# Adding up a tile's 22 terms in four pieces of 32 columns in place of two of 64

**Profiler page.** One profiled execution on the slowest core, in us unless ns is written; L12 is line 12 of the kernel. 1 busy time (PEld: TensorE's weight loads), 2 busy tenths in 40 slices (PEclk: granted clock), 3 DMA queues, 4 the chain that ended last, 5 costly groups with the idle time before them and its releaser, 6 DMA issues. The chain is left out here.

```text
span 1369.8 us, 25759 instructions
## 1 busy us (share of the span) xinstructions
PE 1270.4 (93%) x5752; PEld 1005.4 (73%) x5752; DVE 1125.2 (82%) x2774; ACT 1065.2 (78%) x3043; POOL 860.3 (63%) x747
## 2 busy tenths in 40 slices
PE   0169999999999999999999999999999999999999
PEld 0047778887778877787778778787778778887753
DVE  2059989899997999799997989789997999899930
ACT  1138888789887898788887898788887899789831
POOL 7638858775787658774786758774787645454000
PEclk9999999999999999999999999999999999999999
DMA  7133213211321213211321113211321212211000
GB/s 245 22 89 79 60 48 78 63 48 35 83 68 45 52 46 82 57 47 30 88 63 47 49 48 78 59 48 31 85 64 46 54 47 76 58 48 31 16 1 0
DMA packets 75153, 79.21 MB, mean 58 GB/s; under 512 B 37715, under 2 KB 43987, under 8 KB 74462
## 3 DMA queue, kind: packets, MB, share of 16 engines
q1 hardware_dynamic: 65046, 75.48, 19.6%
q0 software_dynamic: 9984, 2.58, 2.2%
HBM read 11.52 MB, written 0.00 MB: 8 GB/s over the span
## 5 line engine op out<-in xcount | busy, mean ns | idle before, releaser
L466 ACT ACTIVATE terms<-ps_t,x_t 128x128 f32<-128x128 f32 x2560 | 870.6, 557 | 138.6 <-PE ps_t L699 74.9
L575 DVE SCALAR_TENSOR_TENSOR dve_sum<-ps_t,x_t,dve_sum 128x128 f32<-128x128 f32 x1920 | 548.5, 344 | 83.6 <-PE ps_t L699 79.1
L697 PE MATMUL ps_t<-w_hi,x_hi 128*128 128x512 f32 (+1 forms) x1280 | 529.1, 413 | 16.0 <-DVE terms L575 7.2
L698 PE MATMUL ps_t<-w_lo,x_hi 128*128 128x512 f32 (+1 forms) x1280 | 499.6, 390 | 0.0
L699 PE MATMUL ps_t<-w_hi,x_lo 128*128 128x512 f32 (+1 forms) x1280 | 499.1, 390 | 0.0
L248 POOL TENSOR_TENSOR z_lo<-z,z_hi 117x512 fp32r<-117x512 f32 x216 | 280.9, 1301 | 297.1 <-ACT z_hi L430 295.2
L550 DVE TENSOR_REDUCE x<-terms 128x64 f32<-128x1408 f32 x256 | 412.0, 1610 | 0.0
L357 POOL DMA_INDIRECT emb<-in_tbl,ids_cur x312 | 306.5, 983 | 76.1 <-issue 53.3
L697 PEld LDWEIGHTS ps_t<-w_hi,x_hi 128*128 128x128 f32 x1280 | 241.8, 189 | 85.5 <-DVE terms L575 22.2
L237 POOL TENSOR_TENSOR z<-x_shifted,x_copies 117x512 f32<-117x512 f32 x215 | 279.5, 1300 | 32.6 <-DMA x_shifted<-x 31.5
L699 PEld LDWEIGHTS ps_t<-w_hi,x_lo 128*128 128x128 f32 x1280 | 241.3, 189 | 52.0
(11 more groups left out here) (54 smaller groups left out, 517.6 us busy)
## 6 DMA issues: line engine op xcount, KB each, us to landing
x_shifted<-x SPq DMA_DIRECT2D x672, 78.0 KB
x_copies<-x SPq DMA_DIRECT2D x96, 78.0 KB
emb<-in_tbl,ids_cur POOLq DMA_INDIRECT x312
x_diag<-x_t SPq DMA_DIRECT2D x256, 9.8 KB
y_sb<-in_w SPq DMA_DIRECT2D x1, 2496.0 KB, 13.3
w_sb<-in_w SPq DMA_DIRECT2D x1, 2496.0 KB, 19.1
x<-x SPq DMA_DIRECT2D x8, 312.0 KB
x_diag<-in_mask SPq DMA_DIRECT2D x8, 160.0 KB, 2.8
```

The lines of the kernel that those rows point to most:

```text
L466: ins = act.activation(terms[:, s % 2, :, JB * n + x], ps_t[(BANKS * s + q) % T_RING][:, H * x:H * (x + 1)], ACT.Copy, scale=x0_t[:, s, j: ...
L575: dve.scalar_tensor_tensor(to, t_j, x0_t[:, s, j:j + 1], b1_sb[:, :] if n == 0 else mine, ALU.mult, ALU.add).then_inc(dve_steps, 1)
L697: pe.matmul(ps, x1_hi[:, cols], w1_hi[:, js], start=True, stop=False)
L698: pe.matmul(ps, x1_hi[:, cols], w1_lo[:, js], start=False, stop=False)
```

**Old kernel.**

- time, median of 3 (lowest, highest): 1372.21 us (1371.4, 1372.45)
- profiled execution: its time, its span: 1371.61 us, 1369.8 us
- TensorE busy: 1270.4 us, 93%
- VectorE busy: 1125.2 us, 82%
- ScalarE busy: 1065.2 us, 78%
- GpSimd busy: 860.3 us, 63%
- the sums of terms (L550), VectorE: 412.0 us, 256 of 1610 ns
- ScalarE's scalings (L466): 870.6 us, 2560 of 557 ns

**Task.**

```
e  = stack(tbl_f[ids[:, f]])                       # B=1024, F=39, D=16
Xi = X0 = e
for W, b in ((W0, b0), (W1, b1), (W2, b2)):        # H=128
    Xi = einsum('hjk,bjd,bkd->bhd', W.reshape(H, 39, -1), X0, Xi) + b
    res.append(Xi.sum(axis=2))
h = concatenate(res + [dense_ctx], axis=1)
h = relu(h @ W_top1 + b_top1); h = relu(h @ W_top2 + b_top2); y = h @ W_top3
```

**Patch.** The 22 terms of a tile are added up in four pieces of 32 output columns, behind banks 1, 3, 5 and 7 of the following tile, in place of two pieces of 64 columns behind banks 3 and 7. `JOIN_COLS`, and the counts that ScalarE and TensorE wait for, follow from it. Nothing else changes.

```diff
-JOIN_AT = (3, 7)
+JOIN_AT = (1, 3, 5, 7)
 JOINS = len(JOIN_AT)
 JOIN_COLS = H // JOINS
```

**Effect.** New time over old: 1.0017, so close to no change.

| | before | changed |
|---|---|---|
| time, median of 12 runs each (lowest, highest) | 1372.56 us (1371.4, 1373.58) | 1374.57 us (1373.09, 1377.2) |
| ratio, 95% interval | | 1.0017 (1.0009 to 1.0024) |
| profiled execution: time, span | 1371.61, 1369.8 us | 1374.62, 1372.8 us |
| TensorE, VectorE busy | 1270.4, 1125.2 us | 1273.4, 1135.7 us |
| sums of terms (L550) | 412.0 us, 256 of 1610 ns | 447.6 us, 512 of 875 ns |

The change costs 2.0 us (1.2 to 3.3 us by the interval). The forecast was 4 us of gain.

A forecast was written before the change was run, and what follows sets the result against it. TensorE was taken as the bound, so only its 11.4 us of waits on VectorE could be won; some half, less in tiles with the low part of x1, gave about 4 us of gain: 1368.5 us, range 1363 to 1375.

The forecast's parts named there:

- both gaps are filled: bank 9 comes 0.54 - 0.2 = 0.3 us earlier: Pieces behind banks 1 and 5 fill VectorE's idle time, so bank 9 comes 0.3 us earlier, against a 0.28 us mean wait.
- The two gaps of 0.27 us: VectorE has nothing to do for 0.27 us before bank 3 and again before bank 7 of a tile.
- the gain would be less in tiles that carry the low part of x1: VectorE has no gap to fill there, so the expected half of 11.4 us shrinks to about 4 us.
- the 24 waits: TensorE's waits for bank 9, a tile's last bank, between 100 and 1300 us: 6.8 us, mean 0.28 us.
- The 4.6 us for other VectorE banks: TensorE's waits for VectorE banks other than a tile's last, between 100 and 1300 us, counted as winnable: 4.6 us.
- the 11.4 us that could be won: All TensorE waits that VectorE causes between 100 and 1300 us, 6.8 plus 4.6 us; some half expected to vanish.
- The cost of the split: Each split sum costs VectorE about 0.1 us more, a tile about 0.2 us, 128 tiles 26 us; off the path.
- 130 us of slack on average: VectorE's spare time over the kernel, roughly 130 us, said to absorb the 26 us of added sums.
- The feared wait for ScalarE: The piece behind bank 1 at times waits for late ScalarE; part of the slower case, about 1379 us; slower had chance 0.17.
- Its other half: Without gaps in VectorE, two extra fixed costs delay releases; same slower case, 0.05 us a tile, about 1379 us; slower: 0.17.

**Why the forecast of a gain was wrong.**

**What sets the time.** The kernel is bound by TensorE almost everywhere, and by VectorE at the ends of most chunks, in the first tile behind each turn of the loop over blocks, and in the last block. At a chunk's end the path runs from TensorE's last matmul of bank 5, through VectorE's bank 5, low part of x1, feature sum, bank 7, 64 columns of sums and bank 9, to the bank of TensorE that takes the slot of bank 9. In the blocks two to seven, at 18 chunk ends, this path took 6.39 to 6.41 us before, and 6.45 to 6.48 us after the change at 16 of them (the other two hold a wait of some 2 us of another kind, told below); at three more in the first block it went from 6.46 to about 6.53 us. A block's first chunk end takes 8.16 us in both kernels, bound by TensorE's own products. The order in which the pieces stand inside this path is indifferent: with the piece behind bank 5 moved behind the low part of x1, the path stayed 6.46 us and the kernel 0.18% slower than before.

**The main cause of the 2.0 us lost** is that a sum in two pieces takes VectorE 0.05 to 0.06 us longer than in one, where VectorE is the path. Two sums of 704 elements hold it for 1.58 us and one of 1408 for 1.53 us. Some 21 chunk ends at 0.06 us are 1.3 us. Behind each of the five turns of the loop VectorE works without a gap from its first operation of the block to the end of bank 9, with the whole join in between: 8.25 us before and 8.36 us after, and the matmul of TensorE that waits for this bank starts 8.30 and 8.42 us after VectorE's start; these are 0.6 us more. In the last block, where nothing is prepared any more, VectorE is the limit in nearly every tile (busy for 36.00 of 36.00 us from 1276 us on); a tile takes 8.15 us in place of 8.03 us there (from one of ScalarE's stores of y to the next), but an earlier chunk end of that block is shorter by 0.25 us, so that the block as a whole takes 0.04 us longer in the changed kernel and 0.23 us in the one with the piece behind the low part of x1. Together these are 1.9 to 2.1 us, of 2.0 us measured. With the sums split and left at their old places the kernel lost the same 2.0 us (ratio 1.0013, 1.0004 to 1.0023), so the splitting is shown to be the cause, and moving the pieces to where the change has them made no difference that could be measured.

**Two other explanations fall by the traces.** The trace of the changed kernel has two late starts of TensorE, 4.5 us together, and could seem to lose its time there; but the kernel with the piece behind the low part of x1 has none in its trace and is as slow, and a late start is mostly made up (last section). And the granted clock of TensorE reads 0.50, its lower level, in the changed kernel from 64.8 to 95.4 us, where the row of the kernel before reads 1.00; but TensorE was busy in that stretch for 15.95 and 15.86 us, the first matmuls of the first tile take 0.63 us in both, against 0.39 us later, and the tiles begin at 91.99 and 92.09 us. So TensorE ran alike in both there, whatever the row of the kernel before says, and the clock reads 1.00 afterwards in both.

**The step that failed: "both gaps are filled: bank 9 comes 0.54 - 0.2 = 0.3 us earlier".** The two gaps of 0.27 us were read in a tile in the middle of a chunk, and the gain was booked on the waits for bank 9, which lie in the tile at the chunk's end. The gaps were in fact filled, and VectorE was early in the tile at the chunk's end too. But it arrived at bank 5, which TensorE had not made: in the changed kernel VectorE stands idle there for 0.28 or 0.29 us at 23 chunk ends, where it had stood idle at none of these before. Time won ahead of a point at which the engine waits for the bottleneck is lost at that point. The forecast said in passing that the gain would be less in tiles that carry the low part of x1; in fact 17 of the 24 waits (3.6 of 6.8 us) stood behind those tiles, and the gain there was nil. Of the others, five (2.3 us) stood behind the first tile after a turn of the loop and two in the last block, where VectorE has no gap to fill. The 4.6 us for other VectorE banks, which the forecast also counted into the 11.4 us that could be won, are five waits for bank 1, one behind each turn of the loop, where VectorE itself starts late: filling gaps doesn't touch them.

**The waits that it counted did vanish, and were not worth anything.** TensorE's 24 waits for the last bank, 6.8 us, are gone. In their place came waits of 0.28 us at the chunk's start, for the low part of x1, and short ones for other banks. A wait that ends with the same chain of work only changes its name when the chain is reordered. Whoever sees only the new wait takes it for the cause. It isn't: with the piece moved behind the low part of x1 this wait was gone, and the kernel was as slow (1373.65 us, where the kernel before took 1371.6 us).

**The cost of the split was set against slack.** It was put at 0.1 us, from a straight line between a sum and an operation of another kind, and is 0.05 to 0.06 us: the new sum takes 0.87 us and its follower starts 0.79 us after it. But this cost, half as large as forecast, was taken to be free: 0.2 us a tile was set against 130 us of slack on average, and the path at a chunk's end has none. That term, put at nothing, is the measured loss as far as it could be traced.

The Trainium skill, "VectorE: DVE Perf Modes", in the section on the TRN2 errata, gives 58 cycles plus one for each element at 0.96 GHz for an operation from SBUF to SBUF without a faster mode. As an estimate from it, 762 cycles are 0.79 us and 1466 are 1.53 us. The trace agrees from start to start, 0.79 and 1.53 us; the durations that it records are longer, 0.875 and 1.610 us.

**The feared wait for ScalarE** behind bank 1, the forecast's way to a slower kernel, didn't come: the sums waited 0.0 us. Its other half, that the extra fixed costs delay the releases, is what happened, but at 26 places and in the last block and not in every tile: 2.0 us, where the forecast's price for it, 0.05 us a tile, gave about 1379 us.

**What would have been right.** The sums cost time where they stand between bank 5 and bank 9 of a chunk's last tile. With the third piece ahead of bank 5 the path at a chunk's end lost a piece and fell to 6.08 us, and the kernel took 1369.08 us where the one before took 1371.6 us (ratio 0.9983, 0.9974 to 0.9992). In the changed kernel VectorE was 0.37 us early for bank 5 (0.79 us after the start of the piece ahead of it is 660.77 us, and it started at 661.14 us), and that is the time which this order uses: the path is 0.38 us shorter.

**What to carry to other kernels.**

Before a wait is booked as a gain, follow it back to the last point at which the engine that it waits for was itself waiting for the bottleneck: only work between these two points counts, its order doesn't, and what is won ahead of the first point is lost there. Read the gaps in the same tile in which the waits are, not in a neighbour, since one tile in four can have another limit. A fixed cost that is small beside the average slack still counts in full where the engine is the path. A wait that appears after a change is no cause until a kernel without it is faster.

**What was not expected of the hardware.**

At each of the five turns of the loop over blocks VectorE starts the block late, in both kernels: after 2.54 to 2.82 us of idle time before the change, 2.62 to 3.10 us after it. TensorE then waits for VectorE's bank 1 (0.76 to 1.04 us at each turn before the change). At two of the five turns of the changed kernel TensorE itself also began the block some 2 us late (last matmul of the old block, first of the new one):

```profile
543.98 0.34 PE L699 MATMUL ps_t<-w_hi,x_lo 128*128 128x384 f32 x1
546.39 0.50 PE L697 MATMUL ps_t<-w_hi,x_hi 128*128 128x512 f32 x1 [2.08 <-DVE dve_sum L575]
```

The releaser that is named had ended long before: bank 5 was scaled by 542.8 us and the low part of x1 was there at 544.3 us. The kernel with the sums split at their old places had two such late starts in its trace (2.05 and 2.23 us at two other turns). The kernel before, the one with the piece behind the low part of x1 and the one with the third piece ahead of bank 5 had none.

The DMA rows tell late turns from others. In the changed kernel, between 541 and 690 us, 9 packets of instructions ran over a queue q8:

```profile
q8 instruction: 9, 0.15, 0.4%
```

Two of the 9 start before the last matmul of the old block (543.98 us), the others in the course of the new block. The same holds for each of the four late starts in the five traces, and around the 21 other turns q8 carries no packet. The Trainium skill, "Runtime: NRT & Kernel Launch", section "Instruction fetch mechanics", says that a taken branch outside the current window of instructions makes the engine fetch them before it goes on. The packets of this case fit that. That TensorE waited for them is not shown, since the row doesn't name the engine that they are for, and what decides between a late start and none stays open.

A late start costs little. VectorE begins the new block 6.2 to 6.8 us after the old block's last matmul whether TensorE is late or not, and TensorE's wait for its bank 1 is then gone. From that last matmul to the first of bank 5 of the second tile TensorE takes 16.78 to 17.06 us at the three other turns of the changed kernel, and 17.16 and 17.26 us at the two late ones.
